# Cross-attention block: up-projections started three units ahead, across the border between chunks

## The edit

Slot c now runs the groups 3 to 18 (slot 0 all of them from 0). In groups 16, 17 and 18 it starts the units 0, 1 and 2 of its own chunk's up-projection, so each group has one up- and one down-projection. All engines follow the same rule. A ring of three buffers holds the split units, and the last unit of a chunk takes ring place 1, so that the next chunk's unit 0 has place 0 again (`ring`, `last_in_ring`). The drain of the first half stands one group earlier in VectorE's order (group 10), ahead of that group's low half. Attention's steps get new positions from 6 to 32, in slot 1 four or two later. The first layer norm of slot 1's chunk and part of the conversion of w1 and w2 move from slot 1 into the end of slot 0. Left out of the diff below: the lookups by slot in `unit_at` and `plan`, and the removal of the kinds "a", "c", "g" and "n", with which slot 1 normalised its own chunk.

```diff
 PLAN = {
-    0: [("b", 0)], 1: [("b", 1), ("B", 0)], 2: [("b", 2)], 3: [("b", 3), ("B", 1)], 5: [("B", 2)],
-    6: [("Q", 0), ("Q", 1), ("Q", 2), ("Q", 3)],
-    8: [("S", 0)], 9: [("B", 3)], 10: [("S", 1)], 11: [("E", 0), ("E", 1)], 12: [("S", 2)],
-    13: [("U", 0), ("U", 1), ("M", 0)], 14: [("S", 3), ("M", 1)],
-    15: [("Z", 0), ("Z", 1), ("L", 0), ("L", 1), ("E", 2), ("E", 3)],
-    16: [("U", 2), ("U", 3), ("M", 2)], 17: [("M", 3)],
-    20: [("Z", 2)], 21: [("Z", 3)], 23: [("L", 2), ("L", 3)],
-    27: [("V", 0), ("V", 1)], 28: [("V", 2), ("V", 3)],
-    29: [("O", 0), ("R", 0), ("O", 1), ("R", 1), ("G", 0), ("O", 2), ("R", 2), ("G", 1), ("D", 0), ("O", 3),
-         ("R", 3), ("D", 1)],
-    30: [("G", 2)], 31: [("D", 2), ("G", 3), ("N", 0), ("r", 0), ("N", 1), ("r", 1)], 32: [("D", 3)],
-    33: [("N", 2), ("r", 2), ("N", 3), ("r", 3), ("A", 0), ("A", 1), ("C", 0)],
-    34: [("C", 1), ("A", 2)], 35: [("C", 2), ("A", 3)], 36: [("C", 3)],
+    6: [("Q", 0), ("Q", 1), ("Q", 2), ("Q", 3), ("B", 0)],
+    7: [("S", 0), ("B", 1)], 8: [("b", 0)], 9: [("S", 1), ("b", 1)], 10: [("E", 0), ("E", 1)], 11: [("S", 2)],
+    12: [("U", 0), ("U", 1), ("M", 0)], 13: [("S", 3), ("M", 1)], 14: [("E", 2), ("E", 3)],
+    15: [("U", 2), ("U", 3), ("M", 2)], 16: [("Z", 0), ("Z", 1), ("M", 3)], 17: [("L", 0), ("L", 1)],
+    18: [("Z", 2)], 19: [("Z", 3), ("L", 2)], 20: [("L", 3), ("b", 2)], 21: [("b", 3)], 22: [("B", 2)],
+    23: [("V", 0), ("V", 1)], 24: [("V", 2), ("V", 3)],
+    25: [("O", 0), ("R", 0), ("O", 1), ("R", 1), ("G", 0), ("O", 2), ("R", 2), ("G", 1), ("D", 0), ("O", 3),
+         ("R", 3), ("G", 2), ("D", 1)],
+    26: [("D", 2), ("G", 3), ("B", 3)], 27: [("D", 3), ("N", 0), ("r", 0), ("N", 1), ("r", 1)],
+    28: [("N", 2), ("r", 2), ("N", 3), ("r", 3)],
+    29: [("A", 0), ("A", 1), ("C", 0)], 30: [("A", 2), ("C", 1)], 31: [("A", 3), ("C", 2)], 32: [("C", 3)],
 }
...
     21: [("H", 0)], 22: [("H", 1)], 23: [("H", 2)], 24: [("H", 3)],
+    32: [("N", 0), ("r", 0), ("N", 1), ("r", 1)], 33: [("N", 2), ("r", 2), ("N", 3), ("r", 3)],
+    34: [("A", 0), ("A", 1), ("C", 0)], 35: [("A", 2), ("C", 1)], 36: [("A", 3), ("C", 2)], 37: [("C", 3)],
 }
-PLAN_SECOND = {
-    0: [("n", 0), ("g", 0), ("n", 1), ("g", 1)], 1: [("n", 2), ("g", 2), ("n", 3), ("g", 3)],
-    2: [("a", 0), ("a", 1), ("c", 0)], 3: [("a", 2), ("c", 1)], 4: [("a", 3), ("c", 2)], 5: [("c", 3)],
-}
-
-
 def later_in_second(position):
-    return 11 if position == 6 else position + 4 if position < 23 else min(position + 2, 2 * GROUPS - 1)
-
-
-PLAN_LATE = {}
+    return min(position + (4 if position < 21 else 2), 2 * GROUPS - 1)
+
+
+PLAN_SECOND = {}
 for position, steps in PLAN.items():
     for kind, t in steps:
         if kind == "b":
-            PLAN_LATE.setdefault(6 + t, []).append((kind, t))
+            PLAN_SECOND.setdefault(20 + t, []).append((kind, t))
         elif kind == "B":
-            PLAN_LATE.setdefault(4 + 2 * t, []).append((kind, t))
+            PLAN_SECOND.setdefault((16, 17, 24, 25)[t], []).append((kind, t))
         else:
-            PLAN_LATE.setdefault(later_in_second(position), []).append((kind, t))
+            PLAN_SECOND.setdefault(later_in_second(position), []).append((kind, t))
 SUMS_AT = {0: (2,), 2: (3,), 9: (4,), 11: (5,), 12: (6,), 13: (7,)}
-W1_HIGH_AT = ({16: (0, 1), 18: (2, 3), 24: (4, 5, 6, 7)},
-              {5: (8, 9), 6: (10, 11), 10: (12, 13), 11: (14, 15)})
-W1_LOW_AT = ({16: (0, 1), 18: (2, 3)},
-             {0: (4, 5, 6, 7), 5: (8, 9), 6: (10, 11), 10: (12, 13), 11: (14, 15)})
-W2_POOL_AT = {0: 0, 2: 1, 5: 2, 7: 3, 10: 4, 12: 5, 14: 6, 16: 7}
-W2_AT = {2: 0, 4: 1, 7: 2, 9: 3, 12: 4, 14: 5, 16: 6, 18: 7}
+W1_HIGH_AT = ({16: (0, 1), 18: (2, 3), 24: (4, 5, 6, 7), 37: (8, 9)},
+              {6: (10, 11), 10: (12, 13), 11: (14, 15)})
+W1_LOW_AT = ({16: (0, 1), 18: (2, 3), 32: (4, 5, 6, 7), 37: (8, 9)},
+             {6: (10, 11), 10: (12, 13), 11: (14, 15)})
+W2_POOL_AT = ({32: 0, 34: 1, 37: 2}, {7: 3, 10: 4, 12: 5, 14: 6, 16: 7})
+W2_AT = ({34: 0, 36: 1}, {7: 2, 9: 3, 12: 4, 14: 5, 16: 6, 18: 7})
 BIAS_ROWS_AT, BIAS_COLUMNS_AT = 8, 10
...
         def unit_at(c, position):
-            return W2_AT.get(position) if isinstance(c, int) and c == 1 else None
+            return W2_AT[c].get(position) if isinstance(c, int) and c < 2 else None
+
+        def groups(c):
+
+            return range(GROUPS) if isinstance(c, int) and c == 0 else range(LAG, GROUPS)
+
+        def first_units(c, u):
+
+            return isinstance(c, int) and (c == 1 and u < NJ or c == 0 and u >= NJ)
+
+        def ring(u):
+
+            return 1 if u % NJ == NJ - 1 else u % NJ % NG
+
+        def last_in_ring(u):
+
+            return {NJ - 1: NJ - 3, NJ: NJ - 4, NJ + 1: NJ - 1, 2: -2}.get(u, u - NG)
         def w2_blocks(u):
...
                         rstd_of(c, TT + t)
-                    return
-
-                for g in range(GROUPS):
+
+                for g in range(NJ if first else LAG, GROUPS):
                     for position in (2 * g, 2 * g + 1):
                         if attn:
                             for kind, t in plan(c, position):
                                 step(kind, t)
-                        elif position % 2 == 0 and g < TT:
-                            add_b2(g)
-                        if isinstance(c, int) and c == 1 and position in W2_POOL_AT:
-                            weight_sums(W2_POOL_AT[position])
-                        if g < NJ and position % 2 == 0:
+                        elif position % 2 == 0 and g < LAG + TT:
+                            add_b2(g - LAG)
+                        if isinstance(c, int) and c < 2 and position in W2_POOL_AT[c]:
+                            weight_sums(W2_POOL_AT[c][position])
+                        if (ff if g < NJ else attn) and position % 2 == 0:
                             factor_sums(g)
...
                 first = isinstance(c, int) and c == 0
-                for g in range(GROUPS):
+                for g in groups(c):
                     if first and 2 * g == BIAS_COLUMNS_AT:
                         bias_rows(1, D, bias_rows_sb)
-                    if ff and g < NJ:
+                    if ff if g < NJ else attn:
                         act.wait_ge(ff1_done, NJ * c + (g + 1 - NJ))
-                        if g >= 2:
-                            act.wait_ge(g_lo, NJ * c + (g - 1 - NJ))
-                        else:
-                            wait(act, g_lo, NJ * c + (g - 1 - NJ))
+                        wait(act, g_lo, NJ * c + (g - 1 - NJ))
                         for odd in range(2):
                             at, j = 7 * P * odd, 2 * (g % NU) + odd
                             last = nc.scalar.activation(factors[g % 2][:, at:at + HALF],
                                                         ff1_ps[:, g % 2, odd * HALF:(odd + 1) * HALF], ACT.Gelu,
                                                         bias=b1p[:, j:j + 1], scale=col(C1))
                         last.then_inc(g_full, 1)
-                    if ff and 1 <= g <= NJ:
-                        u = g - 1
+                    u = g - 1
+                    if ff if u < NJ else attn:
                         act.wait_ge(g_sum, 3 * NJ * c + 3 * (u + 1 - NJ))
-                        wait(act, ff2_done, NJ * c + (u + 1 - NG - NJ))
-                        nc.scalar.activation(g_pair[u % NG][:, 0], factors[u % 2][:, FACTORS], ACT.Copy, scale=col(SG)
+                        wait(act, ff2_done, NJ * c + (last_in_ring(u) + 1 - NJ))
+                        nc.scalar.activation(g_pair[ring(u)][:, 0], factors[u % 2][:, FACTORS], ACT.Copy, scale=col(SG)
                                              ).then_inc(g_hi, 1)
...
                     add(5, blocks[:, 0:3:2], twice(3, 0), C2)
-                for g in range(GROUPS):
-                    if ff and g == NU + LAG:
-                        drain(0)
+                for g in groups(c):
                     if attn:
                         for kind, t in plan(c, 2 * g):
                             step(kind, t)
                     aside(c, 2 * g)
-                    if ff and 1 <= g <= NJ:
-                        u = g - 1
+                    if ff and g == NU + LAG - 1:
+                        drain(0)
+                    u = g - 1
+                    if ff if u < NJ else attn:
                         dve.wait_ge(g_hi, NJ * c + (u + 1 - NJ))
-                        pair = g_pair[u % NG]
+                        pair = g_pair[ring(u)]
                         low(pair[:, 1], factors[u % 2][:, FACTORS], col(SG), pair[:, 0], g_lo)
...
                             maxima_everywhere(n)
-                old = hT[1 - par]
-                for g in range(GROUPS):
+                for g in groups(c):
                     if isinstance(c, int) and c == 0 and 2 * g == BIAS_ROWS_AT:
                         for n in range(N1):
                             pe.wait_ge(w_loaded[W_1 + n], 16)
```

(32 more changed lines are left out.)

## The program it belongs to

```python
def _forward(query, context, wq, wk, wv, bq, bk, bv, wo, bo, ln1_g, ln1_b, ln2_g, ln2_b, w1, b1, w2, b2):
    q = _layer_norm(query, ln1_g, ln1_b)
    qh = (q @ wq + bq).reshape(Bq, Sq, H, hd)
    kh = (context @ wk + bk).reshape(Bq, Sc, H, hd)
    vh = (context @ wv + bv).reshape(Bq, Sc, H, hd)
    scores = jnp.einsum('bqhd,bkhd->bhqk', qh, kh) * scale
    scores = jnp.where(allowed[None, None, :, :], scores, NEG_INF)
    probs = jax.nn.softmax(scores, axis=-1)
    o = jnp.einsum('bhqk,bkhd->bqhd', probs, vh).reshape(Bq, Sq, Dm)
    x = query + o @ wo + bo
    h = _layer_norm(x, ln2_g, ln2_b)
    ff = jax.nn.gelu(h @ w1 + b1, approximate=False) @ w2 + b2
    return x + ff
```

## Baseline

| | before |
|---|---|
| median of 3 runs | 2074.49 us (2074.45 to 2079.91) |
| profiled execution: its own time / span | 2070.49 us / 2068.4 us |
| mean granted TensorE clock | 0.956 of full speed |
| TensorE matmul busy | 1788.0 us (86%) |
| TensorE weight load busy (overlaps) | 1358.5 us (66%) |
| VectorE busy | 1369.5 us (66%) |
| GpSimd busy | 1084.1 us (52%) |
| ScalarE busy | 950.5 us (46%) |
| up-projection matmuls (L1561) | 737.6 us in 6144, idle before them 98.4 us |
| down-projection matmuls (L1583) | 644.2 us in 5376, idle before them 86.2 us |

### Its profile

The page is one execution under the profiler, slowest core; times in us unless marked ns, Lnnn a source line. Parts: engine busy times, 40 slices in busy tenths (PEclk is TensorE's granted clock), DMA queues, the critical chain, the costliest instruction groups (busy, mean ns, idle before and its releaser), DMA issues.

```text
span 2068.4 us, 39392 instructions
## 1 busy us (share of the span) xinstructions
PE 1788.0 (86%) x15634; PEld 1358.5 (66%) x15634; DVE 1369.5 (66%) x1807; ACT 950.5 (46%) x1331; POOL 1084.1 (52%) x1149
## 2 busy tenths in 40 slices
PE   6657879898798989989798997989889898988998
PEld 3345658676575857667576675767667586766787
DVE  6887767667566766666676666666656676666644
ACT  6754536353453635335353443635345363534542
POOL 2676546464455536456553645545445564645553
PEclk9878999999999999999999999999999999999999
DMA  8510232313123141222413133231312324121210
GB/s 303 123 46 1 47 85 42 82 22 65 47 45 79 31 93 22 60 52 42 91 21 75 29 60 73 42 82 22 65 47 47 77 40 92 22 62 42 42 42 21
DMA packets 297842, 122.97 MB, mean 59 GB/s; under 512 B 271496, under 2 KB 271536, under 8 KB 297520
## 3 DMA queue, kind: packets, MB, share of 16 engines
q1 hardware_dynamic: 297648, 120.38, 26.5%
HBM read 36.07 MB, written 18.87 MB: 27 GB/s over the span
## 4 chain that ended last, share of the span: by engine, by line
POOL 28%; PE 25%; issue 24%; DVE 14%; ACT 4%; DMA 2%; DVEq 2%; SPq 0%; POOLq 0%; ACTq 0%
PE ff_ps L1561 9%; PE at_ps L1305 7%; PE ff_ps L1583 7%; POOL arena L632 6%; POOL arena L633 6%; POOL arena L634 4%; POOL x_sb L614 4%; POOL arena L624 3%; POOL arena L619 3%; DVE arena L1260 3%; ACT arena L893 2%; DVE w_all L964 2%; DVEq L932 1%; DVE arena L964 1%; DVE stats L931 1%
## 5 line engine op out<-in xcount | busy, mean ns | idle before, releaser
L1561 PE MATMUL ff_ps<-arena,w_all 128*128 128x256 f16 x6144 | 737.6, 280 | 98.4 <-ACT arena L885 76.6
L1561 PEld LDWEIGHTS ff_ps<-arena,w_all 128*128 128x128 f16 x6144 | 614.1, 100 | 197.1 <-ACT arena L885 80.5
L1583 PE MATMUL ff_ps<-w_all,arena 128*128 128x256 f16 x5376 | 644.2, 277 | 86.2 <-DVE arena L1260 45.4
L1583 PEld LDWEIGHTS ff_ps<-w_all,arena 128*128 128x128 f16 x5376 | 520.8, 99 | 184.9 <-issue 58.4
L964 DVE SCALAR_TENSOR_TENSOR arena<-arena,scales 128x896 f16<-128x896 f32 x256 | 356.8, 1394 | 292.4 <-ACT arena L893 292.4
L632 POOL TENSOR_TENSOR arena<-arena 128x256 f32<-128x256 f32 x256 | 227.6, 889 | 597.8 <-ACT arena L885 597.8
L885 ACT ACTIVATE arena<-ff_ps,b1p,scales 128x256 f32<-128x256 f32 x512 | 259.4, 560 | 541.1 <-PE ff_ps L1561 367.3
L893 ACT ACTIVATE arena<-arena,scales 128x896 f16<-128x896 f32 x256 | 265.8, 1038 | 69.6 <-POOL arena L634 69.6
L587 POOL TENSOR_TENSOR rstd<-ve,minus_half 128x1 f32<-128x1 f32 x128 | 97.7, 763 | 279.5 <-DVE ve L936 279.4
L812 ACT ACTIVATE norm_hl<-xhat 128x512 f16<-128x512 f32 x120 | 74.0, 628 | 351.6 <-DVE xhat L953 275.8
L633 POOL TENSOR_TENSOR arena<-arena 128x256 f32<-128x256 f32 x256 | 217.4, 849 | 0.0
(11 more groups left out here) (171 smaller groups left out, 1708.1 us busy)
## 6 DMA issues: line engine op xcount, KB each, us to landing
x_sb<-in_x SPq DMA_DIRECT2D x64, 256.0 KB, 2.7
out_x<-arena SPq DMA_DIRECT2D x64, 256.0 KB, 2.2
w_all<-in_L_xattn_w SPq DMA_DIRECT2D x6, 1024.0 KB, 11.0
arena<-in_L_xattn_w SPq DMA_DIRECT2D x4, 1024.0 KB, 11.5
arena<-v_d SPq DMA_DIRECT2D x14, 128.0 KB, 2.7
arena<-in_ctx SPq DMA_DIRECT2D x1, 1024.0 KB, 5.7
arena<-in_L_xattn_wk SPq DMA_DIRECT2D x1, 1024.0 KB, 8.3
arena<-in_L_xattn_wq SPq DMA_DIRECT2D x1, 1024.0 KB, 7.7
```

The lines of the kernel that those rows point to most:

```text
L1561: last = nc.tensor.matmul(ff1_ps[:, g % 2, odd * HALF:(odd + 1) * HALF], s[:, k, cut], old[:, m, k, tokens], start=(odd == 0 and k == 0 an ...
L1583: last = nc.tensor.matmul(ff2_ps[:, bank, side * HALF:(side + 1) * HALF], pair[:, s, m * P:(m + 1) * P], w2_units[:, u % NU, m, a], start= ...
```

## Timing with the edit

New time over old: 0.9389, so faster.

| | before | after |
|---|---|---|
| median of 3 runs | 2074.49 us (2074.45 to 2079.91) | 1949.58 us (1948.77 to 1949.83) |
| profiled execution: its span | 2068.4 us | 1948.0 us |
| mean granted TensorE clock | 0.956 | 0.953 |
| TensorE matmul busy | 1788.0 us (86%) | 1782.5 us (92%) |
| VectorE busy | 1369.5 us (66%) | 1376.3 us (71%) |

The ratio after to before is 0.9389, with a 95% interval of 0.9366 to 0.9412. The forecast was 1926 us; the change won 125 us and not 148 us. The spans of the two profiled executions differ by 120.4 us.

The account below looks back on a forecast made before the run. TensorE was taken to set the pace: 8.5 us (border wait, slow clock), 2.71 and 1.4 us less 2 us leave about 10.6 us at 14 borders, 148 us. So 2074.5 becomes about 1926 us, range 1885 to 1980 us.

Parts of the forecast that it names:

- TensorE's idle time at the border: Steady slots: TensorE sets the pace, so its idle time can be won, about 10.6 us a slot at 14 borders.
- The wait for GELU: Slot border: TensorE's 6.90 us stop until ScalarE has done a GELU should go, as units start ahead of the border.
- The query projection's wait: Query projection: of 2.83 us, caused by ScalarE catching up after the border, half was counted as won, 1.4 us.
- The drain's wait of 2.71 us: First half's drain: issuing it ahead of a unit's low half should remove the 2.71 us wait.
- strongest counter-argument: Full groups: ScalarE's and VectorE's in-order queues block on transposes, waits return, 1 us more a slot, about 2090 us; slower 0.04.
- The slow clock of 1.63 us a slot: Two units after the border wait: 7.03 us at a lower clock against 5.40 us before; the 1.63 us should go.
- The 2 us a slot given back: Deduction of 2 us for sooner value product, ScalarE standing through output projection, and two high halves awaiting a down-projection.

## Looking back

### Why the change won 125 us, and why the forecast was 23 us too high

**Main cause.** Two things together take away TensorE's waits around the border between chunks: units of the up-projection run ahead of it, and attention's steps stand earlier. TensorE's idle time for a GELU, for the query projection and for low halves fell from 146.3 us (76.6 + 40.7 + 29.0) to 6.6 us (0.4 + 1.3 + 4.9). Each part alone wins far less. Against a kernel before of 2073.64 us, the new positions without running ahead took 2017.85 us (56 us less, ratio 0.974), and running ahead with the old positions took 2030.19 us (43 us less, ratio 0.980); both together win 125 us of 2074.49 us (ratio 0.939, 0.9366 to 0.9412). The kernel without running ahead keeps the first two slots as they were before, and the two others do not, but the result does not hang on them: from the output projection of slot 2 to that of slot 15 the mean slot is 122.0 us before, 118.2 us with the new positions alone, 118.4 us with running ahead alone and 112.4 us with both. The three kernels other than the one before all have the first half's drain ahead of a unit's low half. With the new positions alone the GELU wait was nearly gone (8.5 us left of 76.6 us), but the wait for low halves rose to 62.2 us, because the last three groups of a slot have only down-projections, which come faster than the halves. With running ahead alone that wait was gone (5.0 us left), but the next chunk's rows were transposed too late: the query projection waited 55.1 us for them, and the value product 44.4 us in slots 2 to 15 for its probabilities.

**The step that TensorE's idle time at the border is what can be won, 10.6 us in each of 14 slots: right, a little too high.** The mean slot between the output projections of slots 2 and 15 went from 122.0 to 112.4 us, 9.7 us less in each of 13; the slot that the forecast was read from went from 123.06 to 111.43 us, which flatters it. The two ends of the run together became 5 us longer, so a fourteenth slot was not won. The forecast put the border wait to ScalarE standing behind a transpose of the next layer norm. That holds: after the change ScalarE still waits 3.41 us there, TensorE has both kinds of units to run meanwhile, and with the positions moved alone the wait was nearly gone too.

**The wait for GELU, 6.90 us in each of 14 slots (97 us): mis-sized.** It was read at one border. The whole run had 76.6 us in 14 of them, 5.5 us each, so the term was 20 us too high; the idle times by line of the kernel before had shown it. One wait is of 8.56 us (the first), five are of 6.9 to 7.3 us and eight of 3.8 to 5.1 us. ScalarE's timeline before, at the border that the forecast read and at the next:

```profile
1013.62 0.63 ACT L812 ACTIVATE norm_hl<-xhat 128x512 f16<-128x512 f32 x1 [1.22 <-DVE xhat L953]
1016.84 1.93 ACT L885 ACTIVATE arena<-ff_ps,b1p,scales 128x256 f32<-128x256 f32 x4 [2.59 <-issue]
...
1136.41 0.63 ACT L812 ACTIVATE norm_hl<-xhat 128x512 f16<-128x512 f32 x1 [1.34 <-DMA act_T<-norm_hl]
1136.95 1.92 ACT L885 ACTIVATE arena<-ff_ps,b1p,scales 128x256 f32<-128x256 f32 x4
```

At the first, ScalarE stood still for 2.59 us with nothing in the profile to wait for. The run has five such gaps, of 2.56 to 2.59 us, and they stand at the five borders where the loop over pairs of slots starts again, which are the five waits of 6.9 to 7.3 us. So about 2.6 of the 6.90 us are no wait for a transpose. That the restart of the loop causes the gap is read from its places and was not tested.

**The query projection's wait, half of 2.83 us (20 us): mis-sized, the other way.** All of it went, 40.7 to 1.3 us, about 20 us more than forecast. It went with the new positions alone too (0.8 us left). The low halves' wait, which the sum left out, gave 24 us more (29.0 to 4.9 us).

**The drain's wait of 2.71 us, to be gone (38 us): wrong.** It rose from 45.4 to 57.3 us over the run, a miss of 50 us and the largest. The forecast looked only at the one instruction that the drain was moved ahead of. In the kernel with running ahead and attention's steps on their old positions the same move left 2.5 us of the wait, though TensorE's other waits there also gave VectorE time. In the changed kernel the new positions bring it back: by them the last low half of the probabilities stands just ahead of the drain in VectorE's order and itself waits for ScalarE and for a transpose; VectorE began the drain at 913.66 us where the products were complete at 908.9 us. This is the danger that the forecast named as its strongest counter-argument (queues blocked on transposes inside full groups), at this one place. Two kernels show that the place is a compromise. With the drain one low half later the kernel took 1971.82 us (wait 5.9 us in most slots, mostly 3.7 us in the changed kernel). With the drain ahead of the last low half of the probabilities it took 2007.31 us: the drain's wait fell to 1.45 us, and the value product then waited 5.6 us for the transposes. So the place chosen is the best of the three, and the wait left over is the price of two users of VectorE that are both urgent. Whether both waits go if the value product is also placed later was not tried.

**The slow clock of 1.63 us a slot, to be gone (23 us): mis-sized.** At the border it did go: between 928 and 1000 us the granted clock is 1.00. But a slow stretch now follows the drain's wait, and the mean granted clock was 0.956 before and 0.953 after. TensorE's matmul busy time, which is for the same matmuls in both kernels, fell by 5.5 us (1788.0 to 1782.5). For the 12480 matmuls from the output projection of slot 2 to that of slot 15 it fell by 11.3 us (1410.3 to 1399.0); the ends of the run took 5.8 us more, with a granted clock of 0.89 before and 0.86 after up to the output projection of slot 2. Windows of the changed kernel (the first share after the busy times is the granted clock), ahead of the drain's wait and behind it:

```profile
905.00:911.50 6.50, 6.50 (x60) 5.59 (x58) 3.41 (x3) 2.17 (x3) 5.16 (x5) 1.00 0.95 164
915.30:922.00 6.70, 6.62 (x51) 3.68 (x52) 4.52 (x6) 2.39 (x4) 3.99 (x6) 0.56 0.43 82
```

0.56 is mostly the lower level of 1.2 GHz; a down-projection unit of 21 matmuls takes 4.86 us there and 2.46 us elsewhere in the slot. The Trainium skill (TensorE: Matmul & The Clock Gate, Part 1) states that the clock has these two levels and that the array falls back to the lower one when it has stood idle; the trace agrees, with 3.82 us of idle time just before this fall.

**The 2 us a slot given back (28 us): mis-sized.** The value product waits 14.9 us more in the whole run (0.6 to 15.5 us), 12.0 us of it at once in slot 1, where the drain stands ahead of a low half and two halves of the probabilities; with the drain one group later that wait was 2.77 us. No wait of TensorE showed from ScalarE standing through the output projection or from the two high halves that wait for a down-projection of their own group.

**The sum.** The forecast's terms were 97 (GELU), 38 (drain), 23 (clock) and 20 us (query) less 28 us given back, about 149 us. The profiled executions show 76, -12, 5.5 and 39 us less 15 us, and 24 us at the low halves, about 118 us; their spans differ by 120.4 us. The medians differ by 125 us, because the profiled execution of the kernel before (2070.49 us) was 4 us faster than its median. Running ahead and the new places were right as a mechanism; the largest miss was the drain, the other terms were mis-sized, and one was left out.

### What to carry to other kernels

In this kernel a pipeline of several engines is filled and drained at each border between chunks, and running its first stage ahead across the border paid fully only once the serial chain that feeds the next chunk was also moved earlier: the parts won 56 and 43 us and together 125 us. When an instruction is moved earlier in an in-order queue, look at what stands just ahead of it in its new place and what that one waits for. And read a wait that is to be removed from the sum over all borders, not from one: here five of the 14 borders, the one that was read among them, had a gap of 2.6 us in them that the others lack.

### What the runs showed of the hardware

Taking away 116 us of TensorE's idle time (272.4 to 156.3 us, all waits of its timeline added) left the mean granted clock where it was (0.956 and 0.953). In the changed kernel each wait for the drain of 3.6 to 4.7 us in slots 2 to 15 was followed by a slow stretch, in which a unit of down-projections mostly takes 2.4 us more (4.86 instead of 2.46 us), so such a wait costs well over its length.

Behind shorter waits the clock did not always stay up. In the kernel with the drain ahead of the last low half of the probabilities, six matmuls took 0.82 us behind a wait of 1.45 us, at the upper level, and behind the wait of 5.62 us in the same slot it fell; but in slot 2, behind waits of 1.37 and 0.67 us, 15 matmuls took 3.24 us. Windows of that kernel:

```profile
933.00:937.00 4.00, 2.53 (x20) 1.66 (x21) 3.86 (x6) 2.03 (x4) 2.82 (x4) 1.00 0.70 131
942.00:949.00 7.00, 6.03 (x58) 3.57 (x65) 2.76 (x3) 1.63 (x4) 2.24 (x3) 0.58 0.03 6
350.30:354.00 3.70, 3.23 (x15) 2.02 (x15) 3.66 (x4) 0.00 (x0) 3.70 (x4) 0.54 0.22 41
```

In the kernel before, the drain's wait of 2.1 to 2.7 us was followed by a slow stretch in some slots and not in others. Behind one of 2.73 us:

```profile
1329.10:1334.00 4.90, 4.85 (x23) 3.08 (x24) 4.79 (x6) 0.90 (x1) 1.84 (x3) 0.50 0.02 5
```
